# Score maxima of four heads turned by one transpose, and gate logits in four column tiles

## The diff under test

The maxima run four heads ahead of the second scores' slot, with four extra slots in front. Sixteen columns of maxima (four heads) are turned by one transpose in the first slot of each group of four, copied by ScalarE to a tile of 16 partitions, and laid out in row 96 of `qst` by one DMA, which the second scores of that group wait for two slots later. The gate's weights are padded to 32 columns, the four partial products go to four column tiles of one bank in one run, without adding up, and the matmul that turns the logits adds the four parts with a stacked identity. The steps behind come four earlier. The diff leaves out the lines that only widen the test for `first` and `tail`.

```diff
@@ -359,6 +359,8 @@
         wo_hi = sb("wo_hi", [P, KT, D], F32R)
         wo_lo = sb("wo_lo", [P, KT, D], F32R)
         gw = sb("gw", [P, KT, E])
+        gw_wide = sb("gw_wide", [P, KT, HD])
+        pick_logits = sb("pick_logits", [P, 3, E])
         cst = sb("cst", [P, consts.shape[1]])
         ident = cst[:, 0:P]
         tri_f = cst[:, P:2 * P]
@@ -377,7 +379,8 @@
         kst = sb("kst", [P, H, S], F32R)
         v_in = sb("v_in", [P, KB, HALF * HD])
         v_ones = [sb(f"v_ones_{i}", [P, KB, HALF, 2 * HD]) for i in range(2)]
-        m_cols = sb("m_cols", [P, 2, KB])
+        m_cols = sb("m_cols", [P, 2, GH * KB])
+        m_rows = sb("m_rows", [GH * KB, 2, P], F32R)
         p_exp = sb("p_exp", [P, 2, 2, KB, S])
         staged = sb("staged", [P, 2, S])
         o_pack = sb("o_pack", [P, 2, S])
@@ -396,7 +399,7 @@
         neg_half = sb("neg_half2", [P, TT])
         xr = sb("xr", [P, TT, RW])
         x2t = wo_raw
-        logits_t = sb("logits_t", [E, S])
+        logits_t = sb("logits_t", [P, S])
         rt = sb("rt", [P, 12, TT, E])
         r4 = sb("r4", [P, 10, TT])
         mask = sb("mask", [P, TT, E], BF16)
@@ -465,6 +468,8 @@
         sums_stacked = [sem(f"sums_stacked_{i}") for i in range(2)]
         recip_saved = [sem(f"recip_saved_{i}") for i in range(2)]
         recip_spread = [sem(f"recip_spread_{i}") for i in range(2)]
+        m_row_placed = [sem(f"m_row_placed_{i}") for i in range(2)]
+        picks_ready = sem("picks_ready")
 
         def at_least(eng, semaphore, value):
 
@@ -507,21 +512,27 @@
         MOMENTS_AT, *NORM_AT = [divmod(44 + n, KB) for n in range(3)]
         TURN_AT = [divmod(48 + k, KB) for k in range(KT)]
         X2T_AT = [divmod(48 + k, KB) for k in range(KT)]
-        LOGITS_AT = [divmod(52 + 2 * k, KB) for k in range(KT)]
-        TAKE_LOGITS_AT, TURN_LOGITS_AT, SCORES_AT, EXP_AT, MASK_AT = [divmod(59 + n, KB) for n in range(5)]
+        LOGITS_AT = divmod(53, KB)
+        TAKE_LOGITS_AT, TURN_LOGITS_AT, SCORES_AT, EXP_AT, MASK_AT = [divmod(55 + n, KB) for n in range(5)]
 
         RANK_AT, SLOTS_AT = (0, 3), (1, 1)
 
         block = ctx.enter_context(nc.Block())
 
+        AHEAD = GH
+
         def run(eng, slot):
 
+            for h in range(H - AHEAD, H):
+                slot(-1, h)
             for b in range(2):
                 for h in range(H):
                     slot(b, h)
-            with eng.Fori(2, B) as b:
+            with eng.Fori(2, B - 1) as b:
                 for h in range(H):
                     slot(b, h)
+            for h in range(H):
+                slot(B - 1, h)
             for h in range(H):
                 slot(B, h)
             for h in range(2):
@@ -553,7 +564,7 @@
             sp.dma_start(x1_rows[B * S:B * S + 2 * P, :].rearrange("(p j) d -> p (j d)", j=2), zero_rows.rearrange("p j d -> p (j d)")).then_inc(pads_stored, 16)
 
             def slot(b, h, prefetch=True):
-                first, tail = isinstance(b, int) and b == 0, isinstance(b, int) and b >= B
+                first, tail = isinstance(b, int) and b <= 0, isinstance(b, int) and (b >= B or b < 0)
                 u, c = H * b + h, b - 1
                 if h == 0 and not first:
 
@@ -577,6 +588,12 @@
                         sp.dma_start(o_pack[HD * (2 * w + t):HD * (2 * w + t) + HD, part, :],
                                      staged[2 * HD * t:2 * HD * t + HD, w, :]).then_inc(o_stacked[w], 16)
                     sp.dma_start(sums[2 * TT * w:2 * TT * w + 2 * TT, part, :], staged[HD:P:2 * HD, w, :]).then_inc(sums_stacked[w], 16)
+
+                def place_m_rows():
+
+                    n = h // GH
+                    sp.wait_ge(m_row_ready, NG * b + n + 1)
+                    sp.dma_start(f32(qst[SK:SK + 1, GH * n:GH * n + GH, :]), f32(m_rows[:, n % 2, :])).then_inc(m_row_placed[n % 2], 16)
 
                 def spread_recip():
 
@@ -606,6 +623,8 @@
                 if h == 11 and not tail and prefetch:
                     sp.wait_ge(v_ready[1], b + 1)
                     load_v(b + 1, 0)
+                if h % GH == 0 and group_exists(b, h // GH):
+                    place_m_rows()
                 if h % GH == 0 and group_exists(b, h // GH - 2):
                     spread_recip()
 
@@ -709,9 +728,11 @@
                         at_least(act, o_stacked[i % 2], 32 * (NG * b + (h - 5) // GH))
                         at_least(act, sums_stacked[i % 2], 16 * (NG * b + (h - 5) // GH))
                         act.activation(staged[:, i % 2, :], pv_ps[:], ACT.Copy).then_inc(o_staged, 1)
-                    if kb == 2 and head_exists(b, h - 1):
-                        act.wait_ge(m_turned, u)
-                        act.activation(qst[SK:SK + 1, (h - 1) % H, :], turn_ps[0:1, :], ACT.Copy, scale=-1.0).then_inc(m_row_ready, 1)
+                    if kb == 2 and h % GH == 0 and group_exists(b, h // GH):
+                        n = h // GH
+                        act.wait_ge(m_turned, NG * b + n + 1)
+                        at_least(act, m_row_placed[n % 2], 16 * groups_of_parity(b, n) - 16)
+                        act.activation(m_rows[:, n % 2, :], turn_ps[0:GH * KB, 0:P], ACT.Copy, scale=-1.0).then_inc(m_row_ready, 1)
                     if kb == 3 and h % GH == 2 and group_exists(b, h // GH - 2):
 
                         g = (h // GH - 2) % NG
@@ -742,7 +763,13 @@
             dve.tensor_copy(carry[:], cst[:, 2 * P + TT * E + TT:2 * P + TT * E + TT + E]).then_inc(bias_ps_ready, 1)
             dve.memset(f32(bias_rows[:]), 0.0).then_inc(bias_ps_ready, 1)
             dve.memset(f32(row_pick[:]), 0.0).then_inc(bias_ps_ready, 1)
-            dve.wait_ge(bias_ps_ready, 8)
+            dve.memset(gw_wide[:], 0.0).then_inc(bias_ps_ready, 1)
+            dve.wait_ge(bias_ps_ready, 9)
+            dve.tensor_copy(gw_wide[:, :, 0:E], gw[:]).then_inc(picks_ready, 1)
+            for i in range(2):
+                dve.tensor_tensor(pick_logits[:, i, :], ident[:, 2 * i * HD:2 * i * HD + E], ident[:, (2 * i + 1) * HD:(2 * i + 1) * HD + E], ALU.add).then_inc(picks_ready, 1)
+            dve.wait_ge(picks_ready, 3)
+            dve.tensor_tensor(pick_logits[:, 2, :], pick_logits[:, 0, :], pick_logits[:, 1, :], ALU.add).then_inc(picks_ready, 1)
             for row in (0, HD):
                 dve.memset(f32(row_pick[row:row + 1, :]), 1.0).then_inc(bias_ps_ready, 1)
             for k in range(KT):
@@ -757,15 +784,15 @@
             RT_STEPS = 26
 
             def slot(b, h):
-                first, tail = isinstance(b, int) and b == 0, isinstance(b, int) and b >= B
+                first, tail = isinstance(b, int) and b <= 0, isinstance(b, int) and (b >= B or b < 0)
                 u, c = H * b + h, b - 1
                 for kb in range(KB):
-                    if not tail:
-
-                        dve.wait_ge(smax_done, KB * u + kb + 1)
-                        if kb == 0:
-                            at_least(dve, m_turned, u - 1)
-                        dve.tensor_reduce(m_cols[:, h % 2, kb:kb + 1], smax_ps[:, kb % 2, :], AX_X, ALU.max).then_inc(max_done, 1)
+                    if head_exists(b, h + AHEAD):
+                        n, j = divmod(h + AHEAD, GH)
+                        dve.wait_ge(smax_done, KB * (u + AHEAD) + kb + 1)
+                        if kb == 0 and j == 0:
+                            at_least(dve, m_turned, NG * b + n - 1)
+                        dve.tensor_reduce(m_cols[:, n % 2, KB * j + kb:KB * j + kb + 1], smax_ps[:, kb % 2, :], AX_X, ALU.max).then_inc(max_done, 1)
                     if h % GH == 0 and kb == 1 and group_exists(b, h // GH - 2):
 
                         n = h // GH - 2
@@ -784,7 +811,7 @@
                         if (h, kb) == TAKE_LOGITS_AT:
                             dve.wait_ge(gated, b + 1)
                             at_least(dve, logits_turned, c)
-                            dve.tensor_copy(logits_t[:], work_ps[0:E, :]).then_inc(logits_t_ready, 1)
+                            dve.tensor_copy(logits_t[:], work_ps).then_inc(logits_t_ready, 1)
                         if (h, kb) == SCORES_AT:
                             route_scores(b)
                         if (h, kb) == MASK_AT:
@@ -899,36 +926,37 @@
         @block.tensor
         def _(pe):
             pe.wait_ge(const_loaded, 96)
-            pe.wait_ge(bias_ps_ready, 10 + KT)
+            pe.wait_ge(bias_ps_ready, 11 + KT)
+            pe.wait_ge(picks_ready, 4)
             for k in range(KT):
                 pe.matmul(work_ps, bv_wide[:, k, :], wo_raw[:, k, :], start=(k == 0), stop=False)
             pe.matmul(work_ps, ones_f[0:1, :], bo_sb[:], start=False, stop=True).then_inc(gated, 1)
             pe.wait_ge(const_ready, 4)
 
             def slot(b, h):
-                first, tail = isinstance(b, int) and b == 0, isinstance(b, int) and b >= B
+                first, tail = isinstance(b, int) and b <= 0, isinstance(b, int) and (b >= B or b < 0)
                 u, c = H * b + h, b - 1
                 for kb in range(KB):
```

(43 more changed lines are left out.)

## The program it belongs to

```python
Q, K, V = (q @ w_q.T + b_q), (ctx @ w_k.T + b_k), (ctx @ w_v.T + b_v)   # 16 heads of 32
attn = softmax(einsum('bhqd,bhkd->bhqk', Q, K) / sqrt(32))
x = x + tanh(g_xattn) * ((attn @ V) @ w_o.T + b_o)        # q is layernorm(x)
h = layernorm(x)
scores = softmax(h @ gate_w.T)                            # 8 experts, best 2 of each token
x = x + tanh(g_ffn) * sum over the two of score * (silu(h @ w1) * (h @ w3)) @ w2
```

## Where the time went without the edit

| | |
|---|---|
| time, median of 3 runs | 4688.13 us (4686.29 to 4692.4) |
| time of the profiled execution | 4685.17 us, span 4683.5 us |
| TensorE busy | 4486.8 us, 96% |
| VectorE busy | 1995.0 us, 43% |
| ScalarE busy | 1679.4 us, 36% |
| `smax_ps` matmuls, L918, x1024 | 464.4 us; idle before 49.3 us, of it 49.1 for VectorE's maxima |
| maxima, L768, x1024 | 678.4 us, 684 ns each |
| window 1284 to 1800 us (attention): granted TensorE clock | 0.98 of full speed |

### One profiled run, no edit

The page is one execution under the profiler, slowest core; times in us unless marked ns, Lnnn a source line. Parts: engine busy times, 40 slices in busy tenths (PEclk is TensorE's granted clock), DMA queues, the critical chain, the costliest instruction groups (busy, mean ns, idle before and its releaser), DMA issues.

```text
span 4683.5 us, 76050 instructions
## 1 busy us (share of the span) xinstructions
PE 4486.8 (96%) x26378; PEld 3472.8 (74%) x26379; DVE 1995.0 (43%) x3930; ACT 1679.4 (36%) x3184; POOL 696.5 (15%) x542
## 2 busy tenths in 40 slices
PE   8999979999999999997599999999999999999999
PEld 7788834444444544444599999999999999999998
DVE  5545446555665565664323222323232232323322
ACT  2222245555555555553223222323232232323222
POOL 0000011221222222222211100202111020201100
PEclk9999989999999999998799999999999999999999
DMA  6666564444444444442411211312112121311111
GB/s 216 191 208 217 181 168 132 143 130 143 139 141 142 138 136 132 138 140 74 150 35 32 81 36 32 83 38 81 35 33 81 36 85 29 92 27 32 35 27 31
DMA packets 264552, 470.84 MB, mean 101 GB/s; under 512 B 46151, under 2 KB 64967, under 8 KB 264520
## 3 DMA queue, kind: packets, MB, share of 16 engines
q1 hardware_dynamic: 221480, 349.33, 25.9%
q0 software_dynamic: 43040, 121.13, 10.1%
HBM read 276.23 MB, written 176.82 MB: 97 GB/s over the span
## 4 chain that ended last, share of the span: by engine, by line
PE 51%; DMA 0%; DVE 0%; issue 0%; SPq 0%; ACT 0%; POOL 0%; ACTq 0%; POOLq 0%; DVEq 0%
PE up_ps L1338 11%; PE up_ps L1340 11%; PE up_ps L1339 11%; PE down_ps L1352 6%; PE down_ps L1354 6%; PE down_ps L1353 5%; PE turn_m_ps L1322 1%; DMA rows<-pad 0%; DMA xg<-rows 0%; DMA ident_m<-in_ident_dram 0%; POOL out_dram L1178 0%; DVE up_lo L1280 0%; ACT L1220 0%; ACT up_hi L1220 0%; SPq L1141 0%
## 5 line engine op out<-in xcount | busy, mean ns | idle before, releaser
L1338 PE MATMUL up_ps<-xt_hi,up_hi 128*128 128x256 f32 x4416 | 1238.4, 280 | 5.5 <-DVE up_lo L1280 5.5
L1340 PE MATMUL up_ps<-xt_lo,up_hi 128*128 128x256 f32 x4416 | 1233.9, 279 | 0.0
L1339 PE MATMUL up_ps<-xt_hi,up_lo 128*128 128x256 f32 x4416 | 1233.6, 279 | 0.0
L768 DVE TENSOR_REDUCE m_cols<-smax_ps 128x1 f32<-128x512 f32 x1024 | 678.4, 684 | 593.0 <-PE smax_ps L918 580.3
L1338 PEld LDWEIGHTS up_ps<-xt_hi,up_hi 128*128 128x128 f32 x4416 | 830.1, 188 | 9.1 <-issue 5.9
L1340 PEld LDWEIGHTS up_ps<-xt_lo,up_hi 128*128 128x128 f32 x4416 | 831.5, 188 | 0.0
L1339 PEld LDWEIGHTS up_ps<-xt_hi,up_lo 128*128 128x128 f32 x4416 | 827.2, 187 | 3.2
L703 ACT ACTIVATE p_exp<-st_ps 128x512 f32<-128x512 f32 x1024 | 597.3, 598 | 633.8 <-PE st_ps L925 626.0
L1299 DVE TENSOR_TENSOR h_raw<-gated_half,up_ps 128x256 f32<-128x256 f32 x552 | 232.5, 421 | 1123.9 <-ACT gated_half L1239 1123.6
L1239 ACT ACTIVATE gated_half<-up_ps 128x256 f32<-128x256 f32 x552 | 211.5, 383 | 946.8 <-PE up_ps L1340 945.7
L1178 POOL DMA_INDIRECT out_dram<-y,id_u x138 | 214.4, 1554 | 2029.1 <-DVE y L1289 1986.1
(11 more groups left out here) (172 smaller groups left out, 5477.6 us busy)
## 6 DMA issues: line engine op xcount, KB each, us to landing
xg<-rows SPq DMA_DIRECT2D x70, 512.0 KB, 4.0
qst<-q_parts SPq DMA_DIRECT2D x128, 256.0 KB, 4.0
kst<-k_parts SPq DMA_DIRECT2D x128, 256.0 KB, 4.1
up_raw<-in_w_dram POOLq DMA_DIRECT2D x32, 1024.0 KB, 9.0
ctx_raw<-in_ctx_t_dram SPq DMA_DIRECT2D x16, 1024.0 KB, 6.6
x_tok<-in_x_dram SPq DMA_DIRECT2D x16, 1024.0 KB, 8.7
k_parts<-kst_hi SPq DMA_DIRECT2D x64, 256.0 KB, 6.1
k_parts<-kst_lo SPq DMA_DIRECT2D x64, 256.0 KB, 5.4
```

Source lines behind the costliest of these rows:

```text
L768: dve.tensor_reduce(m_cols[:, h % 2, kb:kb + 1], smax_ps[:, kb % 2, :], AX_X, ALU.max).then_inc(max_done, 1)
L1338: pe.matmul(out, up_hi[:, w, k, cols], xt_hi[:, k, :], start=(k == 0), stop=False)
L1339: pe.matmul(out, up_lo[:, w, k, cols], xt_hi[:, k, :], start=False, stop=False)
L1340: last = pe.matmul(out, up_hi[:, w, k, cols], xt_lo[:, k, :], start=False, stop=(k == KT - 1))
```

## On the chip

New time over old: 0.9831, so faster.

The changed kernel takes 4608.12 us (median of 4 runs, 4605.69 to 4611.55) against 4688.33 us before (median of 4 runs): 80 us less, a ratio of 0.9831 with a 95% interval of 0.9818 to 0.9843. The profiled execution took 4608.01 us, its span is 4606.3 us.

What follows compares the result with a forecast made beforehand. TensorE was taken as the limit nearly everywhere in the attention stage, VectorE's maxima close behind in slots without projection or gate work. 4688 - 49 (gate logits) - 41 (transposes) + 10 (start and setup) = 4608 us, range 4585 to 4645 us.

Steps and rivals of the forecast that it cites:

- Column tiles run side by side: Gate logits: four tiles of 32 columns run side by side as tiles of 64 do, four products taking about 1.0 us.
- The gate products' share: Gate logits in the attention stage: 4.1 us shrinks to 1.0, 3.1 us less in each of 16 batches, 49 us.
- Half of the transposes' time is worth something: Transposes of the maxima: about half of the remaining 82 us counts, 41 us; in plain slots a maximum is awaited instead.
- the 0.15 assumed: Transposes of the maxima: the 64 that stay cost an estimated 0.15 us each, 10 us.
- The turning's share: Turning of the maxima: transposes taken off TensorE gain 41 us, before the cost of extra slots and setup.
- Start and setup: Four extra slots in front cost about 11 us, less some 4 at the end, plus 3 of VectorE setup: 10 lost.
- The new DMA lands in time: Issued in a group's first slot behind stack loads needing 4.0 us, wanted about 9 us after that slot's start.
- the strongest way to a slower kernel: Small DMA queues behind 1 MB of loads: 2 us in 64 groups, 128 lost, about 4736; slower by over 0.2%: 0.06.

## Afterwards

### Why the prediction's total was right, and its shares were not

**The main cause: work taken off TensorE where TensorE is the limit.** The forecast was 4608 us, the time is 4608.12 us, 80 us less than before, and TensorE's busy time fell from 4486.8 to 4392.1 us. Two things went off its path: all but 64 of the 1024 transposes that turn the maxima, and most of the time of the gate products. Each half of the change alone gains: the gate logits alone took 4647.0 us against 4691.2 us (44 less), the turning of the maxima alone 4642.4 us (49 less). The two sum to 93 us, the whole gave 80; with intervals of about 8 and 10 us to either side of the halves, that difference is not clear of noise.

**Column tiles run side by side: right.** It was read from the products with V, where four products in tiles of 64 take 1.94 us, and carried over to tiles of 32. Four gate products in four tiles take 1.07 us, and the same four in one tile 3.62 us, 3.4 times as long, which makes the kernel 44 us slower (4652.6 us against 4608.1). The Trainium skill, "TensorEngine Tiling (Array Packing)", section "Theoretical Speedup", gives up to 4 times for a dimension of at most 32. The run agrees.

**The gate products' share, "49 us, all on TensorE's path": the step that failed.** Its size is the smaller miss. The forecast priced a product by its own duration, 1.02 us, and not by the distance between two starts. Timeline of TensorE, kernel before, around one of them:

```profile
1265.78 0.39 PE L925 MATMUL st_ps<-qst,kst 97*128 97x512 f32 x1
1266.10 1.02 PE L999 MATMUL work_ps<-wo_raw,gw 128*8 128x512 f32 x2
1267.05 0.50 PE L918 MATMUL smax_ps<-kst,qst 96*128 96x512 f32 x1
1267.39 0.40 PE L925 MATMUL st_ps<-qst,kst 97*128 97x512 f32 x1
```

Between the two `st_ps` starts lie 1.61 us, where without a product it is 0.47: one costs 1.14 us, four 4.6. In the kernel after the same distance around the run of four is 1.65 us, so that it costs 1.2. That makes 3.4 us a batch instead of 3.1, 54 us in 16. The slots agree: with the routing steps put back to their old place, slots 13 to 15 take 15.1 us instead of 19.6, which is 3.4 us a batch when an estimated 0.36 us of transposes is taken off for each slot.

What was missed is that the change also moves the steps behind the gate logits four earlier. There the routing chain of VectorE meets GpSimd's `ot_lo` and `v_ones` work, in most batches two of its small operations take about 1 us instead of 0.19 (1.03 and 0.94 in the batch at 1254 us), the next maxima come 1.5 us or more late, and TensorE's wait for them grows from 2.8 us to 3.8 or more. With those steps four later and all else as in the changed kernel, it takes 4586.8 us: a loss of 21 us that the sum did not hold.

The Trainium skill, "SBUF — State Buffer", section "SBUF: two separate sides", says that VectorE with two SBUF inputs and a GpSimd operation that reads SBUF take turns at one pair of ports, each for its whole instruction. The trace agrees: the operation that began at 1254.06 us ended at 1255.09, GpSimd's had ended at 1255.04, and all 30 operations of the chain that took over 0.4 us ended 0.05 us behind one of GpSimd's. It is the operations with two tensor inputs that were slow, and a reduction just before and one just after them took 0.18 and 0.19 us.

**Half of the transposes' time is worth something: right in kind, a little small.** The forecast was 41 of 82 us, none of it in the slots without projection or gate work. Four idle transposes put back in slots 2 to 6 and 11 left the time at 4612.4 us, 4 us more and within the noise, where an even price would have made it 34. Put back in slots 7 to 10, 12 and 13 they made it 4642.7 us, 28 to 35 us more. Slots 14, 15, 0 and 1 were not tried this way; with the turning changed alone they get 1.0 us shorter together in each batch, some 15 us, so that about 46 us of the 82 seem to have counted. The transpose that remains costs about 0.1 us (slot 8 is 7.08 us long, slots 9 and 10 are 6.99), a little less than the 0.15 assumed.

**The turning's share, 41 us before costs: too small.** With the turning of the maxima changed alone the kernel gained 49 us net of about 10 us at the start, so some 59. The term that was not in the sum is slot 7 (the slots of a batch count from 0 to 15), in which the output projection begins and which fell from 9.12 to 7.88 us; with its transposes back it is only 0.14 us longer. Most of the other 1.1 us, some 17 us in 15 batches, is TensorE's wait for `ot_lo`, which GpSimd now ends 0.94 us earlier, counted from the start of slot 4. TensorE's waits between 650 and 2090 us (us in total, times, longest), kernel before and kernel after:

```profile
PE work_ps L981 <- POOL ot_lo L666: 15.9, 13, 1.7
```

```profile
PE work_ps L1009 <- POOL ot_lo L685: 7.8, 12, 1.0
```

With the transposes back in that slot the wait is 4.6 us, 11 us less than before. The rest is the clock: in two of twelve batches of the kernel before, slot 7 took 10.2 and 10.3 us at a granted clock of 0.91 and 0.90, in the kernel after it stood at full speed there in all twelve.

The chain to `ot_lo` begins in slot 4: the reciprocals are saved by one DMA, whose landing releases the next. Issue queue of SyncE, kernel before and kernel after:

```profile
1209.38 0.48 SPq L586 DMA_DIRECT2D recip_dram<-recip  x1
1213.89 0.62 SPq L589 DMA_DIRECT2D recip_rows<-recip_dram  x1
```

```profile
1193.67 0.59 SPq L596 DMA_DIRECT2D qst<-m_rows  x1
1194.31 0.57 SPq L603 DMA_DIRECT2D recip_dram<-recip  x1
1197.25 0.64 SPq L606 DMA_DIRECT2D recip_rows<-recip_dram  x1
```

From the save to the next DMA lie 4.5 us before and 2.9 us after in these batches, 4.8 and 3.4 us in the median. Counted from the start of slot 4, the save is issued 0.85 us later than before and the next DMA 0.6 us earlier (medians of 11 batches). The kernels with the turning changed all show that, the one with the gate logits alone does not (the next DMA 7.45 us after the slot's start, against 7.55 before and 6.9 after). Why the save, issued later and behind another small DMA, lands 0.6 us earlier stays open. Neither that DMA's place nor the ScalarE copies that went away were tried alone.

**Start and setup, 10 us lost: a few us too much.** The forecast was 11 us for the slots in front, 3 for setup and 4 won back at the end. The first scores start 0.4 us later, so the setup costs next to nothing; the first product with V starts 10.4 us later; and slots 12 to 15 of the last batch take 4.7 us less than in the other batches. An estimated 6 us are lost.

**The new DMA lands in time: right, but with less to spare than its median says.** That it might queue behind the stack loads was the strongest way to a slower kernel. It is issued 2.9 to 4.0 us after the start of the group's first slot and wanted 9.5 us after it or later. 35 of the 64 landed within 2.1 us, but 29 took 3.2 to 6.4 us. Mostly 2.5 us or more were left, once only 0.6 us. No wait of TensorE names it, so the delay cost nothing here.

So the total was met to 0.1 us by luck: 21 us of loss were missed, and on the other side some 17 us (slot 7), 5 us (the logits' size), 5 us (the transposes) and 4 us (start and end) of gain. These are estimates from the middle batches, and their sum comes out some 10 us above the gain that was measured. Most of that fits the first batch with routing, which gained nothing (96.7 us against 96.2) where a middle one gained 6.2.

### What to carry to other kernels

Price work that is removed slot by slot: in slots where another engine's next result is due anyway, the same 0.36 us was worth nothing (in slot 7, where TensorE waits for GpSimd, 0.14), in the others nearly all of it or more. When a step is moved, look at what the other engines do at its new place, not only at its own cost: moving VectorE's small operations beside GpSimd's cost this kernel 21 us. A DMA's median time to land says little about whether it is always in time; look at the longest. A total that agrees shows little about its terms; the halves have to be run apart.

### What the runs showed that was not expected

- The slow operations of VectorE beside GpSimd, about 1 us instead of 0.19.
- TensorE still waits 2.7 us once in each batch with the routing steps four later, as it did before the change (2.8 us). No run here takes that wait away.
- The save of the reciprocals in slot 4 was through after 3.4 us instead of 4.8 us (medians) when it was issued 0.85 us later, with a small DMA just ahead of it.
- In a long wait TensorE's clock fell. Windows of the kernel after (us, busy us and instructions of PE, PEld, DVE, ACT and POOL, granted clock, DMA share, GB/s):

```profile
1247.00:1255.00 8.00, 7.91 (x37) 3.82 (x36) 6.05 (x14) 3.95 (x8) 2.51 (x3) 1.00 0.50 148
1255.00:1259.00 4.00, 0.54 (x3) 0.10 (x1) 3.59 (x16) 1.57 (x3) 1.03 (x2) 0.88 0.13 34
1259.00:1265.00 6.00, 5.55 (x13) 1.95 (x13) 2.37 (x4) 1.19 (x2) 0.00 (x0) 0.51 0.82 251
1265.00:1272.00 7.00, 6.85 (x40) 3.39 (x38) 4.85 (x11) 3.68 (x8) 0.00 (x0) 1.00 0.22 54
```

TensorE idled for 3.92 us, and from 1259 to 1265 us the granted clock is 0.51 of full speed, the level of 1.2 GHz; there the four products with V took 3.60 us instead of 1.94. So such a wait costs more than its own length. Each of the 14 waits of 3.8 to 4.9 us in the kernel after has such a stretch behind it. From 650 to 2090 us the clock stands at that level for 78 us after and 58 us before, and the mean is 0.97 and 0.98.
